# Row numbers of a scatter copied to a buffer of their own, and tile loads gated by the weighting, in an attention and mixture-of-experts kernel

## What was changed

The row numbers are copied from `xg` to a small buffer `o_dst` by VectorE, and the scatter reads them there. A load into a used buffer waits for the weighting (`o_ok`) of the tile six before and no longer for its scatter. Loads 6 and 7 are issued in front of all pads. GpSimd forms the wait counts of the first scatters inside its last step of the images and not behind it. The counts of the pads (`cnt_i`) are copied right behind the placing of the last image, ahead of the step that stood between.

```diff
+        o_dst = sb("o_dst", [P, RING], I32)
...
             def load_tile(t):
                 row = first_row(t)
                 if not (isinstance(t.j, int) and t.j < RING):
-                    sp.wait_ge(SCAT_C[t.u % 2], 16 * (t.before - RING // 2 + 1))
+                    sp.wait_ge(S["o_ok"], t.j - RING + 1)
                 sp.dma_start(xg[:, t.u, :], xrows[bass.ds(row, P), :]).then_inc(XG_IN[t.u], 16)
...
             store(image(last, 1))
 
-            pad(sp, range(E // 2))
             for j in range(RING, EARLY):
                 load_tile(tile(0, j))
-            pad(sp, range(E // 2, E))
+            pad(sp, range(E))
...
                     g.tensor_tensor(rstd1[:, :], var1[:, :], half[:, :], ALU.pow).then_inc(S["rstd1_ok"], 1)
+                if l0 is None:
+                    first_waits()
                 if l1 is not None:
...
             images(pool, step, None)
-            first_waits()
...
-                g.indirect_dma_start(out, bass.IndirectOffsetOnAxis(xg[:, t.u, COL_DST:COL_DST + 1].bitcast(I32), 0),
+                g.indirect_dma_start(out, bass.IndirectOffsetOnAxis(o_dst[:, t.u:t.u + 1], 0),
                                      o_sb[:, t.u, :], None, compute_op=ALU.add).then_inc(SCAT_C[t.u % 2], 16)
...
             def late_counts():
 
                 dve.wait_ge(S["cnt_ok"], N)
-                v.tensor_copy(cnt_i[:, :], cnt[0:1, N % 2, :]).then_inc(S["cnt_i_ok"], 1)
                 v.tensor_tensor(n_e[:, :], cnt[0:1, N % 2, :], ecap[0:1, :], ALU.subtract).then_inc(S["ne_ok"], 1)
...
                     v.scalar_tensor_tensor(o_sb[:, pr.u, :], B_PR[pr.g][:, 0:C], inv_pr[:, bass.ds(e_pr, 1)],
                                            bpr_s[:, bass.ds(e_pr, 1), :].rearrange("p e c -> p (e c)"), ALU.mult, ALU.add).then_inc(S["os_ok"], 1)
+                    v.tensor_copy(o_dst[:, pr.u:pr.u + 1], xg[:, pr.u, COL_DST:COL_DST + 1].bitcast(I32))
...
             place(last_image, B_RT_LAST)
+            dve.wait_ge(S["cnt_ok"], N)
+            v.tensor_copy(cnt_i[:, :], cnt[0:1, N % 2, :]).then_inc(S["cnt_i_ok"], 1)
             tile_step(None, first[3], first[2], None, known)
             late_counts()
```

## The computation

```python
x = _L0_conv_ref(x, ...)                       # attention over channels, 8 images of 192 x 16 x 16
t = _to_tokens(x)
t = t + _L1_attn_ref(_ln_t(t), ...)            # attention over tokens
t = t + _L1_ffn_ref(_ln_t(t), ...)             # 2048 tokens, 8 experts, 2 of them per token

def _L1_ffn_ref(x, Wr, br, Wfc, bfc, Wproj, bproj):
    probs = softmax(x @ Wr + br)
    topk_w, topk_i = top_k(probs, 2)
    topk_w = topk_w / sum(topk_w)
    for e in range(8):
        w = sum(where(topk_i == e, topk_w, 0.0))
        out = out + w[:, None] * (gelu(x @ Wfc[e] + bfc[e]) @ Wproj[e] + bproj[e])
```

## The kernel as it stood

| | before |
|---|---|
| median of 3 runs | 334.01 us (330.66 to 337.69) |
| the profiled execution: its time, its span | 331.12 us, 329.3 us |
| PE busy | 290.0 us (88%) |
| DVE busy | 237.1 us (72%) |
| ACT busy | 215.7 us (65%) |
| POOL busy | 139.9 us (42%) |
| mean granted TensorE clock | 0.971 |
| PE busy of 20 us, 180 to 200 us | 13.15 us |
| granted clock, 180 to 200 us and 200 to 210 us | 0.83, 0.83 |
| PE busy of 20 us, 290 to 310 us | 19.81 us |

### Profiler output for the unedited kernel

The page is one execution under the profiler, slowest core; times in us unless marked ns, Lnnn a source line. Parts: engine busy times, 40 slices in busy tenths (PEclk is TensorE's granted clock), DMA queues, the critical chain, the costliest instruction groups (busy, mean ns, idle before and its releaser), DMA issues.

```text
span 329.3 us, 9811 instructions
## 1 busy us (share of the span) xinstructions
PE 290.0 (88%) x2949; PEld 257.8 (78%) x2950; DVE 237.1 (72%) x754; ACT 215.7 (65%) x473; POOL 139.9 (42%) x152
## 2 busy tenths in 40 slices
PE   8988999999999999998787597997898999989930
PEld 6768787787978787886686596996897999979920
DVE  2247887878787888989789465776575887867830
ACT  2368686868769686864885264775685787768610
POOL 5000040554436271727375624325345454544451
PEclk9999999999999999999999697999999999999995
DMA  7983527164453726012313623233424334343231
GB/s 186 339 263 126 215 75 242 46 215 123 142 193 76 259 50 237 25 39 55 104 51 57 142 49 51 46 40 48 72 36 58 50 60 60 48 72 48 38 36 12
DMA packets 25131, 33.62 MB, mean 102 GB/s; under 512 B 3088, under 2 KB 22324, under 8 KB 24084
## 3 DMA queue, kind: packets, MB, share of 16 engines
q1 hardware_dynamic: 17956, 26.33, 26.6%
q0 software_dynamic: 7152, 7.02, 14.5%
HBM read 23.16 MB, written 10.17 MB: 101 GB/s over the span
## 4 chain that ended last, share of the span: by engine, by line
PE 38%; DMA 18%; DVE 17%; issue 10%; ACT 5%; SPq 4%; POOL 3%; POOLq 2%; DVEq 2%; ACTq 0%
DMA out<-o_sb,early 11%; PE ps L1438 9%; PE ps L1221 6%; PE ps L1448 6%; PE ps L1222 5%; DMA raw<-w_ffn 4%; PE ps L1376 3%; DMA early<-xrows 3%; DVE st L802 2%; POOL h_sb L560 2%; DVE raw L939 2%; ACT raw L772 1%; PE ps L1399 1%; PE ps L1400 1%; PE ps L1355 1%
## 5 line engine op out<-in xcount | busy, mean ns | idle before, releaser
L592 POOL DMA_INDIRECT out<-o_sb,early x39 | 68.6, 1758 | 77.7 <-DVE o_sb L1164 39.8
L1438 PE MATMUL ps<-xt_sb,raw 128*128 128x128 f16 x1170 | 74.5, 223 | 3.0 <-DVE raw L939 3.0
L1438 PEld LDWEIGHTS ps<-xt_sb,raw 128*128 128x128 f16 x1170 | 69.4, 100 | 3.6 <-ACT xt_sb L611 1.8
L1176 DVE SCALAR_TENSOR_TENSOR raw<-raw,g_sc 128x512 f16<-128x512 f32 x78 | 44.7, 614 | 37.3 <-ACT raw L772 37.3
L1448 PE MATMUL ps<-w_hi,raw 128*128 x468 | 63.3, 250 | 2.2 <-DVE raw L1176 2.2
L767 ACT ACTIVATE raw<-ps,inv_fc 128x512 f32<-128x512 f32 x78 | 41.2, 577 | 32.7 <-PE ps L1438 31.7
L1448 PE MATMUL ps<-w_lo,raw 128*128 x234 | 58.2, 249 | 0.0
L772 ACT ACTIVATE raw<-raw,g_sc 128x512 f16<-128x512 f32 x78 | 43.5, 610 | 0.0
L1448 PEld LDWEIGHTS ps<-w_hi,raw 128*128 128x128 f16 x468 | 39.6, 99 | 4.4 <-issue 2.5
L542 POOL DMA_INDIRECT xrows<-pay,dst x32 | 33.7, 1054 | 12.7 <-issue 12.7
L611 ACT ACTIVATE xt_sb<-ps 128x384 f16<-128x384 f16 x78 | 25.0, 373 | 15.8 <-PE ps L1307 15.8
(11 more groups left out here) (219 smaller groups left out, 560.4 us busy)
## 6 DMA issues: line engine op xcount, KB each, us to landing
raw<-w_ffn SPq DMA_DIRECT2D x8, 1344.0 KB, 7.0
early<-xrows SPq DMA_DIRECT2D x39, 97.0 KB, 2.0
raw<-w_ffn SPq DMA_DIRECT2D x8, 384.0 KB, 4.7
xcm<-x_cm SPq DMA_DIRECT2D x8, 192.0 KB, 4.4
xtm<-x_tm SPq DMA_DIRECT2D x8, 192.0 KB, 4.4
out<-t SPq DMA_DIRECT2D x8, 192.0 KB, 2.0
xrows<-padb SPq DMA_DIRECT2D x15, 97.0 KB, 3.2
bpr_s<-b_pr SPq DMA_DIRECT2D x1, 768.0 KB, 6.9
```

The source lines that it names most:

```text
L592: g.indirect_dma_start(out, bass.IndirectOffsetOnAxis(xg[:, t.u, COL_DST:COL_DST + 1].bitcast(I32), 0), o_sb[:, t.u, :], None, compute_op= ...
L1176: v.scalar_tensor_tensor(g_lo[:, fc.g, a:b, :], g_sb[:, fc.g, a:b, :], g_sc[:, bass.ds(e_fc, 1)], g_hi[:, fc.g, a:b, :], ALU.mult, ALU.sub ...
L1438: last = mm(bank(B_FC[fc.g][h], P, b - a, P)[:, f - a, :], w[:, fc.g, at + f * P:at + (f + 1) * P], xt_sb[:, fc.g, x, :], start=i == 0, st ...
```

## Measured

The kernel now needs 3.9% less time.

| | before | changed |
|---|---|---|
| median, range | 333.13 us (330.66 to 337.69), 4 runs | 321.58 us (316.86 to 323.43), 4 runs |
| ratio to before, 95% interval | | 0.9605 (0.9516 to 0.9694) |
| the profiled execution: its time, its span | 331.12 us, 329.3 us | 321.45 us, 319.6 us |

The kernel is faster, by 11.55 us in the medians and 9.7 us between the profiled executions. The median of before has one run more than the one given above. The ratio leaves out the three slow runs of the eight, each over 1.5% above the fastest of its kernel (337.69 us, and 323.43 and 321.71 us).

A forecast was written before the change was run, and what follows sets the result against it. TensorE was taken to bound the kernel while expert tiles run, about 3.33 us a tile, stopping 12.4 us over seven waits for gathered rows. Sum: 334.0 - 7 - 6.2 = 320.8 us, range 315.5 to 327.

The forecast's parts named there:

- early stretch: Tile 4's first product to tile 9's: 6.2 us stop plus 2.9 low clock less 2 for VectorE, gain 7 us.
- The stop for tile 6's rows: TensorE's longest wait for gathered rows, 6.2 us, goes once loads 6 and 7 are issued in front of the pads.
- The low clock: After tile 6's stop, 30 matmuls took 3.40 and 3.15 us against 1.84 at full clock; together 2.9 us gained.
- the product of tile 8 would run at full clock: The 30 matmuls at 200.50 us, 3.15 us before, would take 1.84 us; part of the 2.9 us clock term.
- What VectorE's order takes back: VectorE copies tile 6's weights only at 183.58 us, behind the late row table, expert words following: 2 us lost.
- The late stretch: The other six waits for gathered rows, 6.2 us, go because loads wait for VectorE's weighting instead of the scatter.
- The tail: Serial scatters behind the last weightings: moves along unchanged.
- the scatters' gate on the output buffer six tiles on: Scatter still gates the write of o_sb, but two tiles, about 6.7 us, plus the load later; all 6.2 us counted.
- The copies of row numbers: 39 VectorE copies, at most about 0.15 us each, hidden in its idle time of about 0.6 us per tile.
- The forecast's strongest objection: 39 copies on the path (5.9 us) and tile 8 taking over tile 6's stop: near 333 us; within 2%, chance 0.1.

The follow-up runs named there:

- the four variants: The changed kernel with one part put back or moved: pads in front 323.32 us, late loads' scatter gate 325.03, two smaller moves back 320.31, weights ahead of tables 316.43.

## Review

### Why the prediction was nearly right in its sum, and where its terms were off

**The main cause.** Loads of gathered rows came too late for TensorE, and the change made them early. Two parts of it each carry a stretch. With only the pads put back ahead of loads 6 and 7, TensorE stopped 4.68 us again for tile 6's rows, and the early stretch (first product of tile 4 to that of tile 9) went from 24.49 to 28.42 us. With only the late loads waiting for scatters again, TensorE waited 6.8 us for rows, and the time from tile 9's first product to the end went from 116.60 to 125.04 us. In each of them the other stretch kept its gain.

**The forecast as a sum** was 334.0 us less 7 in the early stretch (first product of tile 4 to that of tile 9) and 6.2 in the late one (from there to the end), 320.8 us; 321.58 us was measured. The mechanism was right, and every term had the right sign. That the sums agree within 1 us is luck in part: the terms were off in both directions, and the runs of before alone lie between 328.69 and 337.69 us.

**The early stretch, 7 us forecast, was 5.57 us.** From one first product to the next, from tile 4's to tile 9's, the five steps took 9.80, 5.89, 3.16, 6.25 and 4.96 us before and 4.46, 4.66, 4.46, 5.94 and 4.97 us after. The forecast made it of three terms:
- The stop for tile 6's rows, 6.2 us, went entirely, as forecast: no load is waited for after the change.
- The low clock was put at 2.9 us, from the products of tiles 5 and 8 alone. At the first place more came back than forecast: tile 5's product took 1.83 us instead of 3.40, and tile 4's second product behind it 1.48 us instead of 2.52, which the forecast had left out. Counted from start to start the two give 2.57 us. That the product of tile 8 would run at full clock as well was the step that failed: it took 2.65 us instead of 3.15, and the second product behind it 2.31 instead of 1.80, so nothing came back there in this trace. TensorE had stood still before it, for VectorE. With only the late loads' gate put back, TensorE had the very same waits ahead of tiles 5 to 8, and tile 8's product did run at full clock, 1.83 us. So this term could have fallen either way; with it the early gain would have been 30.06 - 23.26 = 6.8 us.
- What VectorE's order takes back was put at 2 us, for tile 6's weights alone. It was 0.96 + 1.18 + 1.14 = 3.28 us of waits ahead of tiles 5, 6 and 7, each for the copy of that tile's weights, which stood behind table work of 1.5 to 2 us. The mechanism is shown: with these copies moved ahead of the tables TensorE's waits for copies of weights fell from 4.6 to 0.4 us, and the stretch to 21.78 us. At equal clock, against the 23.26 us just named, that is a gain of 1.48 us. It is also bounded: waits for the gelu's half grew from 1.2 to 3.0 us, as VectorE is busy 17.39 of 20 us there.

So 6.2 + 2.57 - 3.28 = 5.49 us, against 5.57 measured; a shorter wait for tile 8's weights (1.29 us, before 1.61) and about 0.2 us that each stop costs beyond its idle time nearly cancel in the rest.

**The late stretch, 6.2 us forecast, was 7.24 us.** The forecast took the idle time in the row of waits for gathered rows, and that idle time was right: from 200 us on before, it was 6.2 us in six stops, and after the change there is none from 200 to 290 us. But a stop costs more than its idle time:

```profile
PE ps L1307 <- DMA early<-xrows: 6.2, 6, 1.6
...
219.25 1.83 PE L1438 MATMUL ps<-xt_sb,raw 128*128 128x128 f16 x30
...
223.60 0.34 PE L1307 MATMUL ps<-ident_h,early 128*128 128x128 f16 x3 [1.03 <-DMA early<-xrows]
223.81 1.83 PE L1438 MATMUL ps<-xt_sb,raw 128*128 128x128 f16 x30
```

From 219.25 to 223.81 it is 4.56 us, where a step without a stop takes 3.33: 1.23 us for 1.03 us of idle time. Three others of the six (0.27, 1.37 and 1.27 us idle) cost 0.21 us beyond it as well. One reason can be read in the rows: the last matmul ahead of a turning is shown as 0.25 us long, while the turning starts 0.08 us behind its start when it waits for nothing, and the idle time is counted from the end. Six stops of 0.2 us are 1.2 us, of the size of the 1.0 us by which the forecast fell short. Of the 7.24 us, 7.16 lie between the first products of tile 9 and tile 38 (105.13 against 97.97 us). The tail behind it moved along, 18.71 against 18.63 us, as forecast. The forecast that the scatters' gate on the output buffer six tiles on would not bind held too: no write to it waits for a scatter.

**The copies of row numbers** take 0.14 us each, as estimated (0.15), and in the late stretch they hold nobody up: TensorE is busy 20.00 of 20 us in each window from 230 to 290 us. With the copies kept and the old gate put back on the late loads, the gain of the late stretch was gone, so it comes from the gate. In the early stretch, where TensorE waits for VectorE, a copy pushes what follows it back by 0.06 us (it begins at 184.36 us, the next operation at 184.42). No run left the copies out.

**The forecast's strongest objection** was that tile 8, whose load waits for all pads, would take over the stop. In the changed kernel it did not. But it was near: with the counts copied one step later, TensorE waited 2.63 us for tile 9's rows. That step grew by only 0.47 us and the stretch by 0.56 us, since TensorE would have waited 0.82 us for ScalarE and 1.29 us for weights there in any case.

**3.11 us of the comparison belong to neither stretch.** The changed kernel's trace reaches tile 4's first product at 178.51 us, the trace before at 175.40 and those of the four variants at 175.10 to 175.79. The granted clock was 0.91 at 20 to 30 us and 0.75 at 30 to 40 us in the changed kernel's trace and 1.00 in all the others, and TensorE was idle 0.9 us longer at 20 to 30 us (busy 7.93 us, before 8.85), mostly in a wait for ScalarE of 1.41 us instead of 0.49. What set it off isn't shown, nor whether it is chance. That is why the profiled executions differ by 9.7 us, while the two stretches that the change acts on differ by 5.57 + 7.24 = 12.8 us. The forecast had no such term. The fastest run of the changed kernel, with a span of 315.0 us instead of 319.6, has a mean clock of 0.986 instead of 0.971. It has no trace, but these 3.11 us and the 1.23 us of the clock behind tile 8's product would give 4.3 of the 4.6 us, as an estimate.

### What to carry to other kernels

A ring buffer's load should wait for the last reader of that buffer only. If a slow transfer reads one small column of it, copy the column out, and the transfer's landing leaves the load's path. On an in-order queue, issue first what is wanted first, and look next at the engine that now comes last: here small table work in front of large copies took back 3.28 us of a possible 8.8 in the early stretch, and moving the copies ahead gave 1.5 us of it back at equal clock. When a wait is to be removed, count the stops as well as their idle time: here each cost about 0.2 us more than its row said.

### What the hardware showed beyond that

The same waits did not always bring the same clock. With 0.96, 1.18, 1.14 and 1.29 us of waits ahead of the products of tiles 5 to 8, the thirty matmuls of tile 8 took 2.65 us in the changed kernel's trace and 1.83 us in the trace with the late loads' gate put back. In 197.5 to 200 us and 200 to 202.5 us the granted clock was 0.77 and 0.55 in the first, mixtures of stretches at 1.2 and at 2.4 GHz; in the second it was 1.00, all at 2.4 GHz, from 190 to 205 us. The Trainium skill, page "TensorE: Matmul & The Clock Gate", Part 1, says that the gate is set "based on how busy the PE has been recently" and that the window it goes by "doesn't reset when your kernel starts". By that rule equal waits can fall differently against it, and these two traces agree. What this case teaches is that a term for the clock was good to a microsecond or so: it made 1.23 us here.

An indirect scatter with addition of 98 KB took 3.5 to 4.0 us from issue to landing in the chains of the two kernels from 200 us on, and about 0.9 us more until the next that waited for it was issued. The chain of the changed kernel's last 25 us (start, us, what) shows two such scatters:

```profile
298.09 3.87 DMA out<-o_sb,o_dst
302.17 0.52 issue
...
307.49 3.59 DMA out<-o_sb,o_dst
311.21 0.52 issue
```

The Trainium skill, page "DMA: Bandwidth & Descriptors", section "Anatomy of one DMA — SWDGE (gpsimd) path", fits a DMA issued by GpSimd as 2.0 us plus bytes over 436 GB/s. That gives an estimate of 2.2 us for 98 KB. The measured 3.5 to 4.0 us decide.
